# Cross-attention on one Trainium2 core: probabilities turned by VectorE and DMA, value products in four 64x64 tiles, another order of the MLP

## The diff under test

The eight probability tiles of a slot are turned in 32x32 squares by VectorE in place, and eight DMAs put the squares where they belong in `pt_sb`. TensorE's transposes and both PSUM copies of them go. The value product has V stationary in 64x64 pieces and the probabilities moving, 32 matmuls of 64 columns over four quarters of the array instead of 8 of 128 columns; it runs one slot later, right behind the logits of the next slot. The context comes out with features on partitions, so its split reads `ps_c` by batch parity. V leaves PSUM with one ScalarE copy. V projections move one slot pair later, K is kept for one group only, the output product moves behind the projections. The first MLP block's first product runs in the last two slots, weight splits of the first layer partly during layer 0, and the MLP's next-block work is put in another place of VectorE's and the DMA queue's order.

```diff
+            def turn_probabilities(U):
+                e.wait_ge(S.turned, U + 1)
+                ge(e, S.pv_done, U)
+                for a in range(4):
+                    for k in range(2):
+                        row, t = 64 * (a // 2) + 32 * k, 32 * (a % 2)
+                        e.dma_start(pt_sb[row:row + 32, :, t:t + 32], s_sb[32 * a:32 * a + 32, :, 32 * k:32 * k + 32]).then_inc(pt_ld[U % 2], 16)
...
+            for U in range(LAST):
+                loads(U)
+                turn_probabilities(U)
+                if U % STEPS == 4:
+                    turn_in(U // STEPS + 1)
...
@@ scalar
+            def context_high_of(U, b):
+                e.wait_ge(S.pv_done, U + 1)
...
+                e.activation(by_batch(context(U)[0], b), ps_c[b][:].rearrange("p (s q) -> p s q", q=Q), ACT.Copy).then_inc(S.cxhi_done, 1)
...
+                elif kind == "V":
+                    e.wait_ge(S.v_mm, idx + 1)
+                    e.activation(v_sb[:, idx % PAIRS, :], ps_pr[bank][:], ACT.Copy).then_inc(S.v_ev, 1)
...
+                if U >= 1:
+                    context_high_of(U - 1, 0)
                 e.wait_ge(S.sub_done, U + 1)
                 e.activation(s_sb[:], s_sb[:], ACT.Exp, scale=SCALE).then_inc(S.exp_done, 1)
-                e.wait_ge(S.t_done, U + 1)
-                ge(e, S.pv_done, 2 * U)
-                e.activation(pt_sb[0:64, :, 0::2, :], ps_l[0:64, 0, :]..., ACT.Copy).then_inc(S.pt_lo, 1)
+                if U >= 1:
+                    context_high_of(U - 1, 1)
@@ vector
+                if U > 0:
+                    e.wait_ge(pt_ld[(U - 1) % 2], ((U - 1) // 2 + 1) * 128)
                 e.tensor_tensor(s_sb[:]..., logits, four(mx)..., ALU.subtract).then_inc(S.sub_done, 1)
...
-                e.tensor_tensor(p_sb[:], s_sb[:, :, 0:Q], rc..., ALU.mult).then_inc(S.norm_done, 1)
+                e.tensor_tensor(s_sb[:, :, 0:Q], s_sb[:, :, 0:Q], rc..., ALU.mult).then_inc(S.norm_done, 1)
+                e.wait_ge(S.norm_done, U + 1)
+                e.transpose(s_sb[:, :, 0:Q], s_sb[:, :, 0:Q]).then_inc(S.turned, 1)
...
             for b in range(BLOCKS):
-                for j in range(FT):
-                    e.wait_ge(S.m_ghi, b * FT + (j + 1))
-                    e.tensor_tensor(g_lo[:, j, :], g_raw[:, j % 4, :], g_hi[:, j, :].bitcast(F32), ALU.subtract).then_inc(S.m_glo, 1)
-                    if j == 1 and b + 2 < BLOCKS:
-                        m_stats(b + 2)
-                    if j == 4 and b + 2 < BLOCKS:
-                        m_normalise(b + 2)
+                if b > 0:
+                    for j in range(FT):
+                        gelu_low(b, j)
                 if b + 1 < BLOCKS:
                     m_xlo(b + 1)
+                if b + 2 < BLOCKS:
+                    m_stats(b + 2)
                 e.wait_ge(S.m_res, b + 1)
                 for i in range(2):
                     e.wait_ge(S.m_fc2, b * 2 + (i + 1))
                     e.tensor_tensor(dst, ps_o[i][:], dst, ALU.add).then_inc(S.m_out, 1)
+                    if i == 0 and b + 2 < BLOCKS:
+                        m_normalise(b + 2)
@@ tensor
-            def transposes(U):
-                for i in range(4):
-                    ins = e.transpose(ps_l[:, 0, P * i:P * i + P], p_sb[:, 2 * i:2 * i + 2, :]..., ident[:])
...
             def values(U):
-                for i in range(2):
-                    for j in range(2):
-                        for odd in range(2):
-                            ins = e.matmul(ps_c[i][:, o:o + P], v_sb[:, p0 + i, o:o + K],
-                                           pt_sb[:, 2 * i + j, blocks, :], start=True, stop=True)
+                e.wait_ge(pt_ld[U % 2], (U // 2 + 1) * 128)
...
+                for i in range(2):
+                    for hh in range(HG):
+                        for c in range(2):
+                            for b in range(2):
+                                r, o, k = slice(64 * b, 64 * b + 64), Q * (HG * i + hh), K * hh + 64 * c
+                                ins = e.matmul(ps_c[b][64 * c:64 * c + 64, o:o + Q], v_sb[r, p0 + i, k:k + 64], pt_sb[r, HG * i + hh, :],
+                                               start=True, stop=True, skip_group_check=True)
...
-            for U in range(LAST):
-                first, middle, end = projections(U)
+            for U in range(LAST - 1):
                 logits(U)
                 if U > 0:
+                    values(U - 1)
+                for use in projections(U):
+                    project(use)
+                if U >= 1:
                     output(U - 1)
...
+            logits(LAST - 1)
+            values(LAST - 2)
+            uses = projections(LAST - 1)
+            for use in uses[0:5]:
+                project(use)
+            output(LAST - 2)
+            values(LAST - 1)
+            for use in uses[5:]:
+                project(use)
+            output(LAST - 1)
+            finish(ALL - 1)
```

More of the change, by code:

```diff
@@ L54, in place @@
     return PLACE[idx // HG % GROUPS][idx % HG]
-BIAS_ROWS = {1: 1, 3: 2, 5: 3, 61: 4, 63: 5, 65: 6, 67: 7}
+BIAS_ROWS = {0: 1, 2: 2, 4: 3, 61: 4, 63: 5, 65: 6, 67: 7}
 PARAMETERS = {59: 1, 123: 2}
 def projections(U):
[L66 to L72, removed]
+    n, ph = U // 2, U % 2
+    at = HG * n + HG
+    if U < LAST - 2:
+        uses = ([("V", HG * n + p) for p in range(PAIRS)] + [("Q", at), ("Q", at + 1)] if ph == 0
+                else [("Q", at + 2), ("Q", at + 3)] + [("K", at + h) for h in range(HG)])
+    elif U == LAST - 2:
+        uses = [("V", HG * n + p) for p in range(PAIRS)] + [("F", 0), ("F", 1)]
+    else:
+        uses = [("F", j) for j in range(2, 6)]
     if U in BIAS_ROWS:
-        end = end + [("W", BIAS_ROWS[U])]
+        uses = uses + [("W", BIAS_ROWS[U])]
     if U in PARAMETERS:
[L76 to L81, removed]
+        uses = uses + [("R", PARAMETERS[U])]
+    if U % STEPS == STEPS - 1:
+        uses = uses + [("B", U // STEPS)]
+    if U == LAST - 1:
+        uses = uses + [("F", 6), ("F", 7)]
+    return uses
+PROLOGUE = [("Q", n) for n in range(HG)] + [("K", 0), ("W", 0), ("K", 1), ("K", 2), ("K", 3)]
 def bank_plan():
@@ L87, in bank_plan @@
     for U in range(LAST):
[L88 to L97, removed]
[3 rows of a table removed]
+        seq += projections(U)
+    return {use: (n % 2, seq[n - 2] if n > 1 else None) for n, use in enumerate(seq)}
+PLAN = bank_plan()
+M_BANK = 1 - PLAN[("F", FT - 1)][0]
+PROLOGUE_SPLITS = {("Q", 1): ("k", 1), ("Q", 3): ("q", 2), ("K", 3): ("o", 0)}
+SPLITS = {0: [("v", 1)], 1: [("k", 2), ("o", 1)], 2: [("q", 3), ("v", 2)], 3: [("k", 3), ("o", 2)], 4: [("v", 3)], 5: [("o", 3)],
[3 rows of a table added]
+Z_SPLITS = {10: ("q", 0), 14: ("k", 0), 18: ("v", 0), 22: ("q", 1)}
 def stage_of(U):
@@ L233, in build @@
     z_ld = [S.z_ld0, S.z_ld1, S.z_ld2, S.z_ld3]
+    pt_ld = [S.pt_ld0, S.pt_ld1]
     z_so = [S.z_so0, S.z_so1]
@@ L343, in load_residual, with reload @@
                 e.dma_start(x_st[:], tok(scr[g])).then_inc(S.res_ld, 16)
[L345 to L359, removed]
+            def reload(n, group, g, stage):
+                if n == "q" or stage < LAYERS:
+                    if n == "o":
+                        e.wait_ge(S.o_done, g * STEPS + 2 * group + 2)
+                    else:
+                        e.wait_ge({"q": S.q_mm, "k": S.k_mm, "v": S.v_mm}[n], H * g + HG * group + HG)
+                    load_piece(n, group, stage)
             m0 = ALL
@@ L369, in m_turn, with m_turn_in, loads @@
                     e.dma_start(by_square[b + m0, a], m_st[b % 2][32 * a:32 * a + 32].rearrange("f p (b t) -> f p b t", t=32)).then_inc(S.m_xt_st, 16)
+            def m_turn_in(b):
                 e.wait_ge(S.m_xt_st, b * (P // 32) * 16)
                 e.dma_start(m_t[b % 2][:], by_feature[b + m0]).then_inc(S.m_xt_ld, 16)
-            for g in range(ALL):
+            def loads(U):
+                g, u = U // STEPS, U % STEPS
                 stage = g // BLOCKS + 1
-                if g % BLOCKS == 0 and 0 < g:
-                    reload_o(3, g - 1, stage - 1)
-                    e.wait_ge(S.bw_ok, stage - 1)
-                if g % BLOCKS == BLOCKS - 1:
[L379 to L403, removed]
@@ new lines, in loads @@
+                if u == 0:
+                    if g == 0:
+                        load_next(1)
+                    if g + 1 < ALL:
+                        load_context(g + 1)
+                    else:
+                        e.wait_ge(S.c_ok, ALL)
+                        m_load(1)
+                if u == 2 and g > 0:
+                    load_next(g + 1)
+                if u == 4:
+                    turn_out(g + 1)
+                if u == 6:
+                    load_residual(g)
+                    if g + 1 == ALL:
+                        m_turn_out(1)
@@ new lines, in loads @@
+                if g % BLOCKS == BLOCKS - 1:
+                    if u == 0:
+                        e.wait_ge(S.prm_ok, stage)
+                        load_rows(stage)
```

(208 more changed lines are left out.)

166 lines of the change are left out of this document (64 added, 102 removed), and 6 rows, old and new, of the table SPLITS.

## The computation

```python
def _cross_attention(q_in, kv_in, ...):
    qh = (q_in @ wq + bq).reshape(b, q_len, H, K)
    kh = (kv_in @ wk + bk).reshape(b, t, H, K)
    vh = (kv_in @ wv + bv).reshape(b, t, H, K)
    kh = concatenate([kh, bias_k], axis=1)      # 65 keys
    vh = concatenate([vh, bias_v], axis=1)
    logits = einsum('bqhk,bthk->bhqt', qh, kh) / scale
    weights = softmax(logits, axis=-1)
    ctx = einsum('bhqt,bthk->bqhk', weights, vh).reshape(b, q_len, H * K)
    return ctx @ wo + bo
# B=64, Q=64, D=256, H=16, K=128, F=1024
x = _L0_xattn_ref(x, ctx, ...)
x = x + _cross_attention(_layer_norm(x), ctx, layer 1)
x = x + _cross_attention(_layer_norm(x), ctx, layer 2)
x = x + (gelu(_layer_norm(x) @ w_fc1 + b_fc1) @ w_fc2 + b_fc2)
```

## The kernel as it stood

| what | value |
|---|---|
| median of 3 runs | 2357.41 us |
| the profiled execution's own time, its span | 2357.61 us, 2355.8 us |
| PE / PEld busy | 97% / 83% of the span |
| DVE / ACT / POOL busy | 60% / 42% / 12% |
| DMA, mean of the 16 engines in the main queue | 15.4% |
| share of PE in the chain that ended last | 89% |
| largest lines of that chain | projections L982 45%, output L1079 15%, values L1115 9%, logits L1063 5%, transposes L1097 3% |

### Profiler output for the unedited kernel

One profiled execution on the slowest core, in us unless ns is written; L12 is line 12 of the kernel. 1 busy time (PEld: TensorE's weight loads), 2 busy tenths in 40 slices (PEclk: granted clock), 3 DMA queues, 4 the chain that ended last, 5 costly groups with the idle time before them and its releaser, 6 DMA issues.

```text
span 2355.8 us, 40812 instructions
## 1 busy us (share of the span) xinstructions
PE 2292.1 (97%) x16715; PEld 1960.4 (83%) x16715; DVE 1424.9 (60%) x3019; ACT 993.0 (42%) x1729; POOL 282.4 (12%) x341
## 2 busy tenths in 40 slices
PE   8998999999999999999999999999999999997889
PEld 6776888888888888888888888888888888886778
DVE  7996556565656565656665656565656565665443
ACT  6775343434343434343534343434343434335444
POOL 4443110000000000001321000000000000011110
PEclk9999999999999999999999999999999999999999
DMA  5331001010101010103120101010101010212331
GB/s 178 119 83 36 19 10 45 10 46 10 46 10 46 10 45 10 46 29 108 64 55 10 46 10 43 13 40 15 44 12 41 15 38 18 55 56 78 92 91 54
DMA packets 169124, 105.82 MB, mean 45 GB/s; under 512 B 104525, under 2 KB 154091, under 8 KB 168939
## 3 DMA queue, kind: packets, MB, share of 16 engines
q1 hardware_dynamic: 168938, 103.21, 15.4%
HBM read 73.83 MB, written 29.36 MB: 44 GB/s over the span
## 4 chain that ended last, share of the span: by engine, by line
PE 89%; DVE 3%; issue 3%; DMA 2%; POOL 2%; ACT 1%; SPq 0%; POOLq 0%; ACTq 0%
PE ps_pr L982 45%; PE ps_o L1079 15%; PE ps_c L1115 9%; PE ps_l L1063 5%; PE ps_o L1149 4%; PE ps_l L954 3%; PE ps_l L1097 2%; PE ps_o L974 1%; PE ps_c L964 1%; DMA x_st<-x_scratch 1%; POOL x_st L519 1%; DMA out<-x_st 1%; PE ps_pr L943 1%; PE ps_pr L939 1%; PE ps_pr L946 1%
## 5 line engine op out<-in xcount | busy, mean ns | idle before, releaser
L871 DVE TENSOR_TENSOR cx_lo<-ps_c,cx_hi 128x512 fp32r<-128x512 f32 x256 | 177.0, 691 | 297.2 <-ACT cx_hi L638 297.2
L623 ACT ACTIVATE s_sb<-s_sb 128x520 f32<-128x520 f32 x128 | 81.8, 639 | 579.7 <-DVE s_sb L837 579.7
L579 ACT ACTIVATE q_sb<-ps_pr,prm 128x512 f32<-128x512 f32 x256 | 176.3, 689 | 350.6 <-PE ps_pr L982 350.5
L1079 PE MATMUL ps_o<-w_hi_o,cx_hi 128*128 128x256 f32 x1024 | 300.4, 293 | 5.5 <-POOL w_lo_o L480 5.5
L1079 PE MATMUL ps_o<-w_lo_o,cx_hi 128*128 128x256 f32 x1024 | 287.3, 281 | 0.0
L1079 PE MATMUL ps_o<-w_hi_o,cx_lo 128*128 128x256 f32 x1024 | 287.0, 280 | 0.0
L865 DVE COPY pt_sb<-ps_l 64x512 f32<-64x512 f32 x128 | 88.9, 695 | 308.0 <-PE ps_l L1097 308.0
L1115 PEld LDWEIGHTS ps_c<-pt_sb,v_sb 128*128 128x128 f32 x2048 | 249.4, 192 | 13.2 <-ACT pt_sb L628 1.7
L982 PE MATMUL ps_pr<-h_hi,w_hi_q 128*128 128x512 f32 x640 | 254.3, 397 | 0.8 <-DVE h_lo L743 0.8
L982 PE MATMUL ps_pr<-h_lo,w_hi_q 128*128 128x512 f32 x640 | 254.1, 397 | 0.0
L982 PE MATMUL ps_pr<-h_hi,w_lo_q 128*128 128x512 f32 x640 | 254.0, 397 | 0.0
(11 more groups left out here) (149 smaller groups left out, 4238.5 us busy)
## 6 DMA issues: line engine op xcount, KB each, us to landing
x_st<-x_scratch SPq DMA_DIRECT2D x41, 512.0 KB, 3.9
x_turned<-x_st SPq DMA_DIRECT2D x68, 128.0 KB, 3.3
x_t<-x_turned SPq DMA_DIRECT2D x17, 512.0 KB, 3.6
ct_st<-ctx_t SPq DMA_DIRECT2D x16, 512.0 KB, 4.9
x_scratch<-x_st SPq DMA_DIRECT2D x16, 512.0 KB, 2.9
w_raw_q<-weights SPq DMA_DIRECT2D x12, 512.0 KB, 4.3
z_x<-x SPq DMA_DIRECT2D x32, 128.0 KB, 2.3
z_s<-ctx SPq DMA_DIRECT2D x32, 128.0 KB, 2.2
```

The lines of the kernel that those rows point to most:

```text
L579: e.activation(q_sb[:, place(idx), :], ps_pr[bank][:], ACT.Identity, bias=parameter(0, layer)[:, head:head + 1]).then_inc(S.q_ev, 1)
L623: e.activation(s_sb[:], s_sb[:], ACT.Exp, scale=SCALE).then_inc(S.exp_done, 1)
L871: e.tensor_tensor(cx_lo[:, i, :], ps_c[i][:], cx_hi[:, i, :].bitcast(F32), ALU.subtract).then_inc(S.cxlo_done, 1)
L1079: ins = e.matmul(ps_o[ph][:, D * i:D * i + D], a[:, i, col], b[:, hg, D * hh:D * hh + D], start=(hg == 0 and i == 0 and hh == 0 and n == 0 ...
```

## A guess before measuring

TensorE, running without a gap, was taken to bound the attention slots. From 2357 us, 50 for 128 slots, 40 for the kernel's end and 5 for the first slots came off: 2262 us, 8 times in 10 between 2185 and 2335.

## Measured

Faster: a run takes 8.2% less time than it did.

The changed kernel takes 2165.25 us, the median of 4 runs (2158.37 to 2167.36), against 2357.43 us before (2357.32 to 2359.21). The ratio is 0.918, with a 95% interval of 0.9157 to 0.9199. The profiled execution took 2167.36 us, its span is 2165.6 us, 190.2 us shorter than the span before.

What follows compares the result with a forecast made beforehand.

Steps and rivals of the forecast that it cites:

- TensorE bounds the slots: Attention slots: TensorE runs without a gap, so only work taken off it shortens a slot; about 0.4 us each, 50 us over 128.
- The transposes: Attention slots: TensorE's transposes go, which takes 0.44 us off each slot.
- the size of the new value product: Attention slots: 64 recorded matmuls of 64 columns at 28 ns each, 1.8 us, the same as before.
- this case: Value product in the slots: if the four tiles run side by side, about 1 us, total about 2165 us; no chance given.
- the turned probabilities arrive in time: Next slot's value product, some 14 us after the logits: DMAs land in 3.3 us, some 4 us to spare, no wait.
- the end of the kernel, forecast 40 us: Kernel end: the new order removes most of TensorE's 27.1 us for g_lo and 5.2 us for softmax, about 40 us with weight-load waits.
- waits of the weight loads: Kernel end: waits that go with those for g_lo and softmax, counted in to reach about 40 us; no separate size given.
- the first slots, forecast 5 us: First attention slots: earlier weight splits give about 5 us.

## Afterwards

### Why the time fell by twice the forecast

The main cause is a TensorE that had no gap in the attention slots and got 1.13 us less to do in each of them (118.31 to 109.31 us for eight slots, 142 of the 190 us): 0.69 us by value products that stream on four 64x64 tiles side by side (1.78 to 1.09 us a slot), 0.44 us by transposes that left TensorE. The MLP and the last two slots gave 33.5 us, the start of the kernel and the first slots most of the rest.

**Right: TensorE bounds the slots, and what leaves it is gained in full.** The transposes were forecast at 0.44 us, and that is what went; this is read from the slot before and after, and no run puts them back alone. Where the order of the value products alone was changed so that they took 3.33 us instead of 1.09 us, the kernel became 287.5 us longer, and 128 x 2.24 us are 287 us.

**Wrong: the step that missed is the size of the new value product.** The forecast said that each float32 matmul is two records on one tile, one behind the other, so that four tiles overlap hardly better than two: 28 ns a record, 1.8 us for the 64 of a slot. It measured 1.09 us. The price was carried over from the logits, which alternate between two halves of the array at 34 ns a record, and no row of the kernel before showed what two more tiles would do. The runs show the rate as a matter of how many tiles are in turn: all products of one tile in a row 52 ns a record (3.33 us), two column halves or two row halves in turn 29 ns (1.84 us), four tiles 17 ns (1.09 us). Two products in a row for each of the four tiles still take 1.23 us where an issue held back by a busy tile would take 2.5 us (three of each four records alone at 52 ns), so work waits at its tile while later work goes to other tiles. The Trainium skill, TensorEngine Tiling (Array Packing), section Tiling Modes, says that different tiles can load weights and multiply in parallel; by that rule the traces agree, 52 ns alone and 17 ns four in turn. The missed 0.71 us x 128 are 91 us of the 97 us between forecast and result. With only the order of the products changed, so that two tiles are in turn instead of four, the kernel took 2263.7 us (column halves) and 2259.7 us (row halves), beside the forecast of 2262 us: the forecast described that order. In it the new form costs 1.84 us against 1.78 us for the old one, although it leaves out half of the multiplications, those with zeros; so the value product got cheaper by all four tiles in turn and by nothing less. Why a pair takes 29 ns here and the logits' halves 34 ns was not tried. The forecast did name this case, about 1 us and 2165 us, but outside its range: it was a branch that no row of the kernel before could rule out, and it should have been inside the range with a chance of its own.

**Right in the outcome, wrong in the margin: the turned probabilities arrive in time.** TensorE waits 1.4 us for them in the whole kernel. The forecast had 4 us to spare by the 3.3 us in which similar DMAs land. The landing was even shorter, 2.0 us, but the eight issues take 0.61 us each in the queue, 5.2 to 6.0 us together, and in two neighbouring slots only 1.6 and 0.4 us were left. A row that gives the time from issue to landing says nothing of how long eight issues take.

**Right in the path, near in size partly by luck: the end of the kernel, forecast 40 us.** The last two slots and the MLP are 33.5 us shorter with 5.6 us of projections newly among them, 39 us like for like; the MLP from the first block's second product on gave 28.5 of the 33.5 us (208.1 to 179.6 us). With only VectorE's order of the MLP put back, TensorE waited 26.6 us for g_lo again instead of 3.8 us, and the kernel took 2197.2 us instead of 2165.25 us. So 32 us are this order: normalising a later block, for which VectorE must first wait for GpSimd (16.0 us in all in that run, 4.6 us in the changed kernel), no longer stands among the parts that TensorE's next product needs. The waits are the forecast's path. But they are 27.1 and 5.2 us, and the forecast reached 40 us by adding waits of the weight loads, which lie in the same gaps (30.5 us beside the 27.1 us) and cannot be gained twice. What the runs show in their place is TensorE's clock: for the same 1104 recorded matmuls of the MLP TensorE is busy 184.3 us at a granted clock of 0.93 before, 182.6 us at 0.92 with the old order put back, and 172.2 us at 1.00 after.

**Right in size: the first slots, forecast 5 us.** TensorE's 5.5 us of waits for the weight splits in the first slots are gone. The stretch of the slots gave about 13 us beyond the 142 us. Besides these 5.5 us, 1.8 us of waits for the softmax are gone and the value product of one slot, 1.1 us, moved behind the stretch; some 4 us are not assigned. What the forecast left out is the start: the first logits come only 2.1 us earlier although 5.6 us of projections no longer stand ahead of them, so what is ahead of them otherwise became 3.5 us longer. There TensorE's waits for VectorE's part of layer 0's softmax rose from 6.0 to 11.0 us; whether the weight splits that moved there caused it was not tried.

### What to carry to other kernels

Price small matmuls by the tiles in turn, not by a rate per instruction: look which tiles the row that you borrow a price from alternates between, and set the loops so that neighbouring products lie on different tiles, rows or columns alike. In this kernel the loop order alone is worth 287.5 us, between one tile after the other and four in turn. When such a kernel has one price that no row can show, give it its own chance and let the range reach it. On an engine that prepares data for two consumers, put the work for the far one behind the work for the near one. A wait of the matmul engine can cost more than its length: here 23 us more of waits came with 10 us more of busy time at a lower granted clock.

### What was not expected of the hardware

- A float32 record on a 64x64 tile takes 52 ns with one tile in turn, 29 ns with two, 17 ns with four; a second set in the same slot took 14.5 ns a record. The Trainium skill, TensorE: Matmul & The Clock Gate, section Wait — 56ns, not 53.3ns?, has a floor of about 25 ns from start to start however small the product. The trace differs, 17 ns on average over four tiles in turn, and the measurement decides.
- Two column halves of the same rows overlap as well as two row halves: 1.84 us for both orders, against 3.33 us for one tile at a time.
- An issue of a 32 KB DMA with 128-byte pieces took 0.61 us of the queue (585 to 1830 ns), while a load of 512 KB took 0.37 us; with 1024 such DMAs the queue has 278,528 packets more and its share of the 16 engines rose from 15.4% to 25.9%, and TensorE waited 1.4 us in all for them.
- In the MLP, 23 us more of waits came with 10 us more of TensorE's busy time (182.6 us against 172.2 us for the same 1104 recorded matmuls) at a granted clock of 0.92 instead of 1.00.
